# Reordering the score tiles, maximum tiles and side products inside each quarter of an attention step

## What was changed

The order on TensorE in each quarter was: maximum 0, scores 0, scores 1, side product, maximum 1, scores 2, maximum 2, values, maximum 3, scores 3, side product. It becomes: maximum 0, scores 0, maximum 1, side product, maximum 2, scores 1, scores 2, values, maximum 3, scores 3, side product. `tiles[2]` now holds maximum 1 and then scores 2, where it held scores 1 and then maximum 2. VectorE's order follows: maximum 0, scores 0, maximum 1, maximum 2, then the low part of the side product, scores 1, scores 2, maximum 3, scores 3. The waits that guard the tiles are renumbered. No instruction on data is added or taken away.

```diff
-                if m in (0, 1):
+                if m in (0, 3):
                     pe.wait_ge(s_maxed, n)
-                elif m == 2:
-                    pe.wait_ge(s_sub, t.at(2 * LT, 4 * p + 4))
+                elif m == 1:
+                    pe.wait_ge(s_sub, t.at(2 * LT, 4 * p + 1))
                 else:
                     pe.wait_ge(s_maxed, n - 1)
...
-                max_tile(par if of == 0 else 1 - par, 1 if of == 0 else of - 1, i, tiles[2 if m == 2 else 0])
-
-            def last_of_tile_2(t, p, qkv):
-
-                if MAXES_AHEAD - LT + 4 * p + 2 < 8 or qkv:
-                    pe.wait_ge(s_maxed, t.at(2 * LT, MAXES_AHEAD + 4 * p + 3))
+                max_tile(par if of == 0 else 1 - par, 1 if of == 0 else of - 1, i, tiles[2 if m == 1 else 0])
+
+            def middle_of_tile_2(t, p, qkv):
+
+                if MAXES_AHEAD - LT + 4 * p + 1 < 8 or qkv:
+                    pe.wait_ge(s_maxed, t.at(2 * LT, MAXES_AHEAD + 4 * p + 2))
                 else:
-                    pe.wait_ge(s_sub, t.at(2 * LT, 4 * p + 4))
+                    pe.wait_ge(s_sub, t.at(2 * LT, 4 * p + 1))
...
                     scores(t, par, u, tiles[1])
-                    if p == 0:
-                        pe.wait_ge(s_maxed, t.at(2 * LT, MAXES_AHEAD - 1))
-                    else:
-                        last_of_tile_2(t, p - 1, qkv)
                     if p == 1 and before:
                         pe.wait_ge(s_zrow, t.at(1))
-                    scores(t, par, u + 1, tiles[2])
+                    maximum(t, par, p, 1, qkv)
 
                     side_of(t, 2 * p)
 
-                    maximum(t, par, p, 1, qkv)
+                    maximum(t, par, p, 2, qkv)
                     pe.wait_ge(s_sub, t.at(2 * LT, u + 3))
-                    scores(t, par, u + 2, tiles[1])
-                    maximum(t, par, p, 2, qkv)
+                    scores(t, par, u + 1, tiles[1])
+                    middle_of_tile_2(t, p, qkv)
+                    scores(t, par, u + 2, tiles[2])
...
                     maximum(t, par, p, 3, qkv)
-                    pe.wait_ge(s_sub, t.at(2 * LT, u + 5))
+                    pe.wait_ge(s_sub, t.at(2 * LT, u + 4))
                     scores(t, par, u + 3, tiles[1])
 
                     if p == 0 and before:
-                        last_of_tile_2(t, p, qkv)
+                        pe.wait_ge(s_sub, t.at(2 * LT, u + 5))
                         key_totals(t - 1, 1 - par, tiles[2])
...
                     shifted(t, u, tiles[1])
-                    shifted(t, u + 1, tiles[2])
                     maximum(t, p, 1, qkv)
+                    maximum(t, p, 2, qkv)
                     if side_groups(t)[2 * p]:
                         side_low(*side_groups(t)[2 * p])
...
-                    shifted(t, u + 2, tiles[1])
-                    maximum(t, p, 2, qkv)
+                    shifted(t, u + 1, tiles[1])
+                    shifted(t, u + 2, tiles[2])
                     maximum(t, p, 3, qkv)
                     shifted(t, u + 3, tiles[1])
```

More of the change, by code:

```diff
@@ L1085, in maximum @@
                 if step < 8 or qkv:
-                    reduce_max(t.at(2 * LT, MAXES_AHEAD + 4 * p + m), 0 if 8 <= step < 16 else 1, step % 8, tiles[2 if m == 2 else 0])
+                    reduce_max(t.at(2 * LT, MAXES_AHEAD + 4 * p + m), 0 if 8 <= step < 16 else 1, step % 8, tiles[2 if m == 1 else 0])
                 if step == 7:
```

## What the kernel has to compute

```python
def group_norm(x, w, b):          # 32 groups, EPS = 1e-05
    xg = x.reshape(B, NUM_GROUPS, -1)
    mean = xg.mean(axis=-1, keepdims=True)
    var = xg.var(axis=-1, keepdims=True)
    xg = (xg - mean) * jax.lax.rsqrt(var + EPS)
    return xg.reshape(B, C, H, W) * w[None, :, None, None] + b[None, :, None, None]
...
B, C, H, W = x.shape              # 16, 512, 32, 32
nh, hd = (NUM_HEADS, C // NUM_HEADS)   # 8, 64
L = H * W
h = group_norm(x, norm_w, norm_b)
qkv = jnp.einsum('oc,bcl->bol', qkv_w, h.reshape(B, C, L)) + qkv_b[None, :, None]
qkv = qkv.reshape(B, 3, nh, hd, L)
qkv = jnp.transpose(qkv, (1, 0, 2, 4, 3))
q, k, v = (qkv[0], qkv[1], qkv[2])
scale = hd ** (-0.5)
attn = jax.nn.softmax(jnp.einsum('bnqd,bnkd->bnqk', q, k) * scale, axis=-1)
h = jnp.einsum('bnqk,bnkd->bnqd', attn, v)
h = jnp.transpose(h, (0, 1, 3, 2)).reshape(B, C, L)
h = jnp.einsum('oc,bcl->bol', proj_w, h) + proj_b[None, :, None]
return h.reshape(B, C, H, W) + x
```

## The kernel as it stood

| | |
|---|---|
| time before, median of 3 runs | 3497.13 us (3496.37 to 3500.94) |
| profiled execution, its own time | 3501.51 us |
| span of its profile | 3499.7 us |
| PE (TensorE matmul) busy | 3391.2 us, 97% |
| DVE (VectorE) busy | 2793.4 us, 80% |
| POOL (GpSimd) busy | 2703.1 us, 77% |
| ACT (ScalarE) busy | 1953.3 us, 56% |
| chain of work that ended last | PE 93%, DVE 2% |

### Its profile

One profiled execution on the slowest core, in us unless ns is written; L12 is line 12 of the kernel. 1 busy time (PEld: TensorE's weight loads), 2 busy tenths in 40 slices (PEclk: granted clock), 3 DMA queues, 4 the chain that ended last, 5 costly groups with the idle time before them and its releaser, 6 DMA issues.

```text
span 3499.7 us, 59973 instructions
## 1 busy us (share of the span) xinstructions
PE 3391.2 (97%) x23628; PEld 1417.3 (40%) x23628; DVE 2793.4 (80%) x2786; ACT 1953.3 (56%) x2315; POOL 2703.1 (77%) x1385
## 2 busy tenths in 40 slices
PE   2799999999999999999999999999999999999999
PEld 1433444444444444444444444444444444444443
DVE  6688888888888888888888887888888888887776
ACT  3355555555555555555555555555555555555554
POOL 0378878878878888878878878878878878877875
PEclk9799999999999999999999999999999999999999
DMA  3011221222221222222222221222222221221212
GB/s 106 19 52 39 65 69 57 66 68 57 65 68 57 66 68 57 66 68 57 65 69 57 67 67 57 66 68 57 67 67 57 66 68 57 67 67 44 58 53 91
DMA packets 232489, 218.83 MB, mean 63 GB/s; under 512 B 131728, under 2 KB 140048, under 8 KB 232208
## 3 DMA queue, kind: packets, MB, share of 16 engines
q1 hardware_dynamic: 232208, 214.99, 21.6%
HBM read 179.38 MB, written 35.00 MB: 61 GB/s over the span
## 4 chain that ended last, share of the span: by engine, by line
PE 93%; DVE 2%; SPq 1%; ACT 1%; DMA 1%; issue 1%; POOL 0%; DVEq 0%; ACTq 0%; POOLq 0%
PE pv L577 26%; PE side L475 10%; PE side L476 9%; PE side L477 9%; PE tile L520 9%; PE tile L561 6%; PE tile L565 6%; PE tile L563 6%; PE side L487 3%; PE side L489 3%; PE side L488 3%; PE tile L586 2%; DVE prob_all L1054 1%; DMA z_cols<-z_rows 1%; SPq L379 1%
## 5 line engine op out<-in xcount | busy, mean ns | idle before, releaser
L1197 POOL TENSOR_TENSOR key_sums_all<-key_sums_all,prob_all 128x1024 f32<-128x1024 f32 x765 | 1808.6, 2364 | 394.9 <-ACT prob_all L796 329.2
L796 ACT ACTIVATE prob_all<-prob_all,exp_bias 128x1024 f32<-128x1024 f32 x1024 | 1173.2, 1146 | 1135.3 <-DVE prob_all L1054 1119.1
L1038 DVE TENSOR_REDUCE neg_max<-tile 128x2 f32<-128x1024 f32 x1024 | 1245.3, 1222 | 572.6 <-PE tile L520 572.2
L1054 DVE TENSOR_TENSOR prob_all<-tile,shift 128x1024 f32<-128x1024 f32 x1024 | 1215.5, 1208 | 16.9 <-PE tile L565 8.0
L577 PE MATMUL pv<-prob_all,v 128*64 128x512 f32 x4096 | 936.5, 599 | 0.3 <-ACT o_raw L816 0.3
L577 PEld LDWEIGHTS pv<-prob_all,v 128*64 128x64 f32 x4096 | 270.7, 136 | 539.9 <-issue 528.6
L520 PE MATMUL tile<-k_hi,q_hi 64*128 64x512 f16 x2048 | 410.4, 398 | 16.2 <-DVE neg_max L1038 10.7
L1194 POOL TENSOR_TENSOR key_sums_all<-prob_all 128x1024 f32<-128x1024 f32 x128 | 302.5, 2364 | 137.9 <-ACT prob_all L796 137.9
L561 PE MATMUL tile<-q_hi,k_hi 64*128 64x512 f16 x2048 | 389.7, 377 | 8.1 <-DVE prob_all L1054 8.0
L475 PE MATMUL side<-h_hi,w_hi 128*128 128x512 f16 x1016 | 388.9, 383 | 3.0 <-DVE k_lo L1028 1.6
L565 PE MATMUL tile<-q_hi,k_lo 64*128 64x512 f16 x2048 | 389.9, 377 | 0.0
(11 more groups left out here) (119 smaller groups left out, 3240.0 us busy)
## 6 DMA issues: line engine op xcount, KB each, us to landing
shift<-neg_rows SPq DMA_DIRECT2D x256, 256.0 KB, 3.9
denom<-inverse_sums SPq DMA_DIRECT2D x256, 128.0 KB, 3.0
x_res<-in_x SPq DMA_DIRECT2D x120, 256.0 KB, 3.0
out_y<-y_tile SPq DMA_DIRECT2D x120, 256.0 KB, 3.6
x_norm<-in_x SPq DMA_DIRECT2D x58, 512.0 KB, 3.7
group_stats<-channel_stats SPq DMA_DIRECT2D x58, 96.0 KB
z_cols<-z_rows SPq DMA_DIRECT2D x256, 2.0 KB, 2.1
prob_all<-in_L_conv_qkv_w SPq DMA_DIRECT2D x3, 1024.0 KB, 11.5
```

The costliest lines, as they stand in the source:

```text
L796: act.activation(prob[u % SLOTS], prob[u % SLOTS], ACT.Exp, bias=exp_bias[:, 0:1], scale=SCALE).then_inc(s_exp, 1)
L1038: dve.tensor_reduce(neg_max[qh][:, :, j, kh], bank[:], AX_X, ALU.max, negate=True).then_inc(s_maxed, 1)
L1054: dve.tensor_tensor(prob[u % SLOTS], bank[:], shift[qh][:], ALU.add).then_inc(s_sub, 1)
L1197: pool.tensor_tensor(acc, acc, prob[u % SLOTS], ALU.add).then_inc(s_pool, 1)
```

## Expected

The prediction took TensorE to bound the kernel, with VectorE having 2 us or more to spare in the steady quarters. It summed 3497.1 + 9.1 (late z_cols) - 1 (first steps) = 3505 us, between 3493 and 3517.

## Timing with the edit

About level: a run takes 0.36% more time than it did.

The changed kernel takes 3510.77 us in the median (3509.11 to 3511.68), the kernel before 3497.91 us (3496.01 to 3500.94): a ratio of 1.0036, 95% interval [1.0026, 1.0045], or 12.9 us more. The profiled executions span 3509.9 and 3499.7 us, 10.2 us apart.

What follows compares the result with a forecast made beforehand.

Steps and rivals of the forecast that it cites:

- TensorE's own work stays as it is; only waits can move.: All stretches of maximum and score tiles: no matmul removed, each still begins and ends next to the same kinds of products.
- A wait of the reciprocal over 0.56 us stops TensorE afterwards, one over 1.0 us before.: Second quarter: VectorE's wait for z_cols delays maximum 1, needed by scores 2; tolerance 0.56 us after, about 1.0 before.
- Net +9.1 us: Second quarter, late z_cols: loss of 14.4 us afterwards against 5.3 before, so 9.1 us more.
- the 21 late waits of the kernel before: Reciprocal's waits for z_cols of 0.92 to 1.73 us, together 26.2 us, from which the losses were reckoned.
- The first steps give back 1 us.: First four steps, whose quarters lack a side product and wait for VectorE: earlier maxima may return 1 us.
- The way to the other side: Probabilities written at other times, z_cols always early, no step stops: about 3491 us; chance 0.09 for faster by over 0.2%.
- the forecast's 8.1 us: Whole kernel: the predicted change, +9.1 us for late z_cols less 1 us from the first four steps.

## Looking back

### Why the prediction came near, and what it missed

The change made the kernel 12.9 us slower (ratio 1.0036 [1.0026, 1.0045]); the forecast was 3505 us, between 3493 and 3517, with a chance of 0.49 for slower by over 0.2%. The time was 3510.77 us. The direction, the range and one of the two mechanisms were right; the second mechanism was missing, and that the sum came within 6 us all the same was luck, since terms off in the other direction covered most of it.

**The cause, in two parts of like size.** Both are waits of TensorE on another engine that the old order had hidden.

1. *The late landing of z_cols.* In the second quarter VectorE takes a reciprocal that needs z_cols, a DMA's result, which in 19 of 56 steps landed 0.3 to 1.2 us late. Scores 0 and maximum 1 stand behind it in VectorE's order, and TensorE's scores 2 need maximum 1's tile. In these steps TensorE lost 9.6 us, where the old order lost 5.4. With the reciprocal alone moved between scores 0 and maximum 1 the changed kernel took 3499.12 us, 11.7 us less; with the next cure already in, 10.4 us less.
2. *The late copy of the last side product.* Scores 1 and 2 now come close together and late in a quarter, so in the fourth quarter ScalarE does their exponentials, the normalisation of an image, the next exponential and then this copy in one run. It ends 1.21 us after the next step begins, where it ended after 0.97. And the new order puts the next side product, into the same bank, 1.20 us after the step's start instead of 1.63. It needs the bank free 0.14 us before it starts, so it starts 0.15 us late in each step. With the normalisation alone moved into ScalarE's earlier pause of 2.70 us, the changed kernel took 3500.96 us, 9.8 us less. With the first cure already in, the same move gave 8.6.

With both cures the new order takes 3490.56 us, 6.9 us less than the kernel before beside it, and a steady step takes 52.38 us, as an undisturbed one of the old order. So no third cost lies in the order itself. Nor is the whole 6.9 us the order's own gain: the old order with its reciprocal moved back behind scores 1 took 3495.43 us (ratio 0.9993, against 0.9978). The 4.9 us between the two are, by their profiles, 1.6 us up to the first key totals, 3.0 us in the three steps behind them, and 0.3 us in all the rest.

**Point by point.**

- *"TensorE's own work stays as it is; only waits can move."* Right. An undisturbed steady step takes 52.38 us in the old order and in the new one with both cures. What a change between the kinds of products costs is seen at the start of a side product: it comes 0.31 us after the last maximum matmul, where matmuls of a kind follow after 0.215 us. The Trainium skill, TensorEngine Tiling (Array Packing), Key Properties, says that a change of tiling mode drains TensorE. The trace agrees in that about 0.1 us is added at a change; what fills it, it does not show. As the number of such changes in a quarter is the same in both orders, it moved nothing.
- *A wait of the reciprocal over 0.56 us stops TensorE afterwards, one over 1.0 us before.* Right. In the profile after, 19 waits between 400 and 3350 us exceed 0.56 us, by 10.0 us in all; each made its stretch longer by the wait less 0.58 or 0.59 us, 9.6 us together. In the profile before it was the wait less 1.00 us.
- *Net +9.1 us for it* (14.4 after, 5.3 before). The loss after was 9.6 us by the profile (10.4 with the last step) and 11.7 by the run that took it away; the loss before 5.4 by the profile and 1.6 by the run. The net is 4.2 by the two profiles (5.0 with the last step) and about 10 by the runs. The tolerances were measured well, but the 21 late waits of the kernel before were carried over with their sizes. Two of them lie in steps that do not count here, and the other 19 came to 24.2 us before and 20.6 after. The number of late landings hardly changes from profile to profile (19 to 21 of 57 in ten). Which net is nearer stays open, as the times of one kernel also go along with TensorE's mean granted clock (the kernel before took 3493.4 to 3494.6 us at 0.994 and 3496.5 to 3502.8 at 0.991 or 0.992).
- *The first steps give back 1 us.* Right in sign and about right in size: a step without the side products that nothing disturbs takes 50.27 us after and 50.50 before, 0.7 us in three. The other 2.9 us of the measured 3.6 are one step of the kernel before, which took 53.54 us. There VectorE waited 1.87 us for the shift, TensorE then stood idle for 1.4 us where 0.7 is usual in these steps, and its granted clock was 0.5 for 3.4 us from 218.3 us on; the kernel after was not disturbed in that place. That is a matter of the execution and not shown to be one of the order, though the two profiles of the old order both have the lower clock there and only one of eight of the new order has.
- *What failed: the sum had no term for ScalarE.* The prediction looked for what each tile's reuse waits for on VectorE, and did not ask what the side products wait for. The change moved a side product 0.43 us nearer to the one before it, and ScalarE's copy in between had 0.52 us of room by the trace of the kernel before: 0.97 us after the step's start it was over, and the product came no sooner than 1.63 us. Of that 0.66 us, 0.14 are spent between the copy's end and the product's start. The 0.43 us alone would have fitted; the 0.24 us by which the later exponentials delay the copy made it not fit. This term is 8.0 us by the profiles and 8.6 to 9.8 by the runs. In the two profiles, 10.2 us apart, the forecast's 8.1 us are 4.9 too many for z_cols, lack 2.6 of the first steps' gain, and lack this 8.0 and 1.6 us of cost at the last step and the start: errors of both signs that nearly cancel.
- *The way to the other side, that z_cols would land early always (3491 us).* It did not: 19 of 56 landings were late, and what each late one meets is a packet of the queue that loads instructions, which the new order does not take out of its way. But 3491 is nearly what the new order takes once nothing stands behind the landing and ScalarE's copy is in time (3490.56 us).

**What stays open.** In all ten profiles every late landing of z_cols (201 of 201) meets a packet of the instruction queue within 3.2 us of the first of its four issues, and of the timely ones 2 of 369 do. In 141 of the 201 late landings one of the four issues takes the sync engine 0.7 to 1.8 us instead of 0.6. No run changed these loads, so this is a match in time and not a proof, and why one issue is held up is not shown.

### What to carry to other kernels

When work is put in another order on the engine that sets the time, list for every piece what it waits for and by how much that came early. Two pieces brought nearer together use up the room of the copy between them, and other engines' work that moves in bursts uses it up from the other side. A short operation that waits for a DMA belongs where the next things in its engine's order have room for the latest landing, not for the usual one. But moving it too far back has a price too: here one place later gained 11.7 us, and two places later gained nothing (3512.73 us), since transfers issued in a fixed order hang on it (the shift of the next quarter came too late).

### What the runs showed of the hardware

- Transfers issued by one engine behind one that waits for a landing wait with it. With the reciprocal about 2 us later (3.61 us after the quarter's first maximum begins instead of 1.55), the shift's transfers, which needed nothing from it, were issued at 617.62, after the denominators' had taken the queue from 613.83 for 3.68 us (one of their four issues took 1.88 us, usually 0.59), and VectorE waited 1.98 us. With the two exchanged, GpSimd waited 257.1 us in all for the denominators, and the kernel took 3543.9 us.
- A busy share of TensorE without a gap does not mean that it did not wait. The 0.15 us per step, 8.8 us in all, left hardly a trace in its waits (0.4 us for this copy between 400 and 3300 us), and showed only in the starts of the matmuls.
- Small transfers landed late whenever instructions were being loaded. In 201 of 570 landings of z_cols, over ten profiles, the last transfer came over 0.2 us late, each time with a 16 KB packet of the instruction queue under way; in the step at 1501 us one issue took 1.50 us instead of 0.60.
- A long wait of TensorE in the first steps was followed by a lower clock. In the kernel before it stood idle for 1.44 us up to 217.0 us and for 0.72 up to 218.1, and its granted clock was then 0.50, the lower of its two levels, for 3.4 us; its next score matmuls started 0.43 us apart instead of 0.215.
